# Graph attention with a feed-forward layer on one core: eight of sixteen chunk slots in a run-time loop, and steps reordered on three engines

## The chip, the cores and the metric

One core of a Trainium2 chip runs the kernel. The metric is the device time of one execution in microseconds (us). The engines are named as in the profile: PE (TensorE), DVE (VectorE), ACT (ScalarE), POOL (GpSimd) and SP (SyncE, which here only issues transfers). PEld is the weight load of PE, and a trailing q (PEldq, DVEq) is the sequencer of an engine, which handles waits, branches and registers.

## What is computed

N = M = 4096 rows, D = 128 columns, all float32:

```
e   = input1 @ a1 + (input2 @ a2).T          # input1 = layernorm(x)
e   = where(e > 0, e, 0.2 * e)
att = softmax(where(adj > 0, e, -9e15), axis=1)
att = 0.1 * att * sum(adj, axis=1) + 0.9 * adj
x   = x + att @ input2
x   = x + layernorm(x) @ weight.T + bias
```

`adj` is a 4096 x 4096 matrix of zeros and ones.

## The kernel before

The rows of x are worked on in 16 chunks of 256 (two tiles of 128). For each chunk the kernel brings 2 MB of `adj` (as bfloat16, four transfers of 512 KB, one a quarter) into one of four buffers `adj_b`, and PE multiplies three things of 32 column blocks each: the raw `adj` by `w_y` (into `acc_y`, called `y_product` or `y_quarter`), the mask `plus` (edges with e > 0) by `w_u` (into `acc_u`), and the mask `minus` (the other edges) by `w_v` (into `acc_v`). A tile takes 32 matmuls for each of the three, so a chunk takes 192.

**The engines' programs are written out by hand**, each for itself, and they meet at counting semaphores. A chunk c has a "slot" on every engine:

- ACT computes the sign tests of the next chunk (`sign_tests(c + 1, q)`, four quarters q, line 449, eight instructions each) into `steep`, which has two halves. It takes the `acc_u` sums out of PSUM (`numerator`, line 462), and it makes two copies: `copy_spread(c + 2)` (line 472) brings a row of per-node scores out of PSUM, and `copy_turned(c - 1)` (line 478) the transposed, normalised rows. An `exps` (line 457) stands behind quarter 3. In slot 1 the order is: quarters 0 and 1, both numerators, the two copies, quarters 2 and 3. From slot 2 on the copies come last.
- DVE makes the masks of the next chunk from `adj` and `steep` (`masks(c + 1, q)`, lines 757 and 760), the epilogues of the two tiles (lines 790 to 814), `post_start` (the moments of the finished rows, line 821), `post_end` (normalising them, line 829), and the statistics of a later chunk (`pre_start(c + 2)`, lines 739 to 747). In slot 0 the masks of quarters 1 to 3 stand last, right ahead of `post_start(0)`. From slot 1 on the epilogue of the second tile stands between them.
- POOL has in iteration c: `post(c - 1)` (the reciprocal root, lines 374 and 377, for which `post_end` waits, then two adds), `row_sums(c + 2)`, then `load_adj(c + 4)` (four transfers issued, line 334, once `y_done` and `minus_ready` tell that the buffer is free), then `factors(c + 2)`.
- PE has, in slot c, the products of `plus` and `minus`, then a small product `spread(c + 2)` (line 579), `turn(c - 1)` (the transpose, line 568), `y_product(c + 2, 0)`, `linear(c - 1)` (the feed-forward product, line 593) and `y_product(c + 2, 1)`. `linear(c - 1)` waits for both ACT copies of the slot: `copy_turned(c - 1)` by `xnt_ready` and `copy_spread(c + 2)` by `s1_ready`.

Ahead of slot 0 the weights are made. ACT computes `bd` (line 512) from `bd_arg`, and per quarter the values of v (`value_v`, line 503, eight instructions), their high halves (`high_v`, line 494), those of u (`high_u`, line 488), and the sign tests of chunk 0. DVE makes the low halves between the masks of chunk 0, and POOL makes `d_lifted` (line 390, `bd` times 4096) and other columns. At the very end every engine jumps over a general path that these inputs don't need (a taken branch, line 702 on PE). All 16 slots are unrolled in the program. The only lines that a sentence can't replace are the orders and the waits of the small product:

```
order = [0, 1, "first", "second", 2, 3, "copies"] if c == 0 else \
    [0, 1, "first", "second", "copies", 2, 3] if c == 1 else \
    [0, 1, "first", 2, 3, "second", "copies"]

def linear(n):
    pe.wait_ge(xnt_ready, n + 1)
    pe.wait_ge(s1_ready, min(n + 4, CHUNKS))
```

Of the kernel before, what the change touches and what calls it, by code (L numbers as in the profile page):

```python
# [41 lines left out]
def gnn_ffn(nc, x, adj, in2, a1, a2, w_t, bias, s1_rows, out):  # L42
    with ExitStack() as ctx:  # L43
# [187 lines left out]
        def run_slots(slot):  # L231

            for c in range(CHUNKS):
                slot(c, c % BUFS)

        def landed(n, b):

            return 16 * (n // 2 + 1)

        def adj_in(n, f):  # L240

            return 16 * (n // BUFS + 1)

        def inner(c):

            return c >= 1

        def ahead(c, k):

            return c + k < CHUNKS  # L250
# [73 lines left out]
        def _(pool):  # L324
# [13 lines left out]
            def row_sums(n, b):  # L338

                wait_apart(pool, pre_moments, TILES * (n + 1))  # L340
                nc.gpsimd.tensor_scalar(pre_var[:, :], pre_mv[:, :, 1], EPS, None,  # L341
                                        ALU.add).then_inc(pre_pool, 1)
                pool.wait_ge(pre_pool, PRE * n + 1)
                nc.gpsimd.tensor_tensor(pre_rstd[b][:, :], pre_var[:, :], neg_half[:, :],  # L344
                                        ALU.pow).then_inc(pre_pool, 1)
                pool.wait_ge(pre_pool, PRE * n + 2)
                pool.wait_ge(pre_scaled, n + 1)
                if n >= 2:
# [92 lines left out]
        def _(act):  # L441
            def sign_tests(n, q, b):

                h = q % 2
                if q >= 2 or n >= 1:
                    act.wait_ge(plus_ready, 4 * n + q - 1)
# [6 lines left out]
            def exps(n, b):  # L453
                act.wait_ge(pre_pool, PRE * (n + 1))
                if n >= 2:
# [9 lines left out]
            def copy_spread(n, b):  # L465

                act.wait_ge(s1_spread, n + 1)
                if n >= 2:
# [22 lines left out]
            def high_v(q):  # L491

                act.wait_ge(v_val, q + 1)
                nc.scalar.activation(w_v[:, q * QJ:(q + 1) * QJ, 0, 0:D], val_v[q % 2], ACT.Copy,
                                     scale=WSCALE).then_inc(v_high, 1)

            def value_v(q):
# [3 lines left out]
                for k in range(QJ):  # L501
                    jt = q * QJ + k
                    ins = nc.scalar.activation(val_v[q % 2][:, k, :], in2_f[:, jt, :], ACT.Copy,
                                               scale=bd[:, 1, jt:jt + 1])
                ins.then_inc(v_val, 1)

            copy_spread(0, 0)
            act.wait_ge(s2_signs, 1)
            act.wait_ge(s1_ready, 1)
            sign_tests(0, 0, 0)  # L510
            act.wait_ge(bd_arg_ready, 2)
            nc.scalar.activation(bd[:, :, :], bd_arg[:, :, :], ACT.Exp).then_inc(bd_ready, 1)
            act.wait_ge(bd_ready, 1)
            for q in range(QUARTERS):
                value_v(q)
                high_u(q)
                high_v(q)
                if q:
                    sign_tests(0, q, 0)
# [4 lines left out]
            def slot(c, f):  # L524
                b = f % 2
                def prepare(q):
# [6 lines left out]
                order = [0, 1, "first", "second", 2, 3, "copies"] if c == 0 else \  # L533
                    [0, 1, "first", "second", "copies", 2, 3] if c == 1 else \
                    [0, 1, "first", 2, 3, "second", "copies"]
                for step in order:
                    if step == "copies":
                        if ahead(c, 2):
                            copy_spread(c + 2, b)
                        if inner(c):  # L540
                            copy_turned(c - 1)
                    elif step == "first":
# [5 lines left out]
                    if step == 3 and ahead(c, 1):  # L548
                        exps(c + 1, 1 - b)

            run_slots(slot)
# [10 lines left out]
        def _(pe):  # L562
# [8 lines left out]
            def spread(n, b):  # L571

                pe.wait_ge(pre_pool, PRE * n + 3)
                if n >= 1:
                    pe.wait_ge(s1_ready, n)
                if n >= 4:
# [6 lines left out]
            def linear(n):  # L583
                pe.wait_ge(xnt_ready, n + 1)
                pe.wait_ge(s1_ready, min(n + 4, CHUNKS))
                if inner(n):
                    pe.wait_ge(out_ready, n)
                if n == RANGE_AT:
# [85 lines left out]
            def slot(c, f):  # L674
# [3 lines left out]
                if c == 1:  # L678
# [20 lines left out]
            run_slots(slot)  # L699
# [32 lines left out]
        def _(dve):  # L732
# [30 lines left out]
            def linear_part(n, t, b):  # L763
# [6 lines left out]
                if n >= 2:  # L770
# [62 lines left out]
            def finish(n, b):  # L833
                dve.wait_ge(ffn_done, n + 1)
                dve.wait_ge(x1b_ready, n + 1)
                if n >= 2:

                    dve.wait_ge(out_stored[b], 16 * (n // 2))
                if n == RANGE_AT:
# [73 lines left out]
            def low_v(q):  # L913
# [22 lines left out]
            low_y(2)  # L936
            dve.wait_ge(bd_ready, 1)
            value_u(0)
            low_y(3)
# [15 lines left out]
            def slot(c, f):  # L955
                b = f % 2
                if inner(c):
# [3 lines left out]
                    if c >= 2:  # L961
# [4 lines left out]
                if c == CHUNKS - 1:  # L966
# [6 lines left out]
                order = [0, "first", "second", 1, 2, 3] if c == 0 else \  # L973
# [12 lines left out]
            run_slots(slot)  # L986
# [138 lines left out]
```

## Time and profile before

| what | value |
|---|---|
| median of 3 runs | 394.79 us (393.51 to 394.89) |
| the profiled execution | 394.79 us |
| its span, first to last instruction | 393.0 us |
| outside the span | 1.8 us |
| busy: PE, DVE, ACT, POOL | 367.2, 311.6, 250.6, 128.2 us |
| share of PE in the chain that ended last | 89% |
| matmuls of 258 columns | 3072, of which 32 take 3.58 us on the chain |

The chain that ended last is followed back from the last instruction: at each step to what released it. Busy PE time is the sum of overlapping matmuls, so the chain's steps are the better measure of how fast PE goes. A number in brackets at the end of a timeline row is the idle time before the row, with what ended it.

### The profile page before, as it was taken

The page shows a single profiled execution, that of the slowest core. Times are in us where ns is not written, and L with a number is a line of the kernel's source. Part 1 is how long each engine was busy: PE and PEld are TensorE (multiplying, and loading weights), DVE is VectorE, ACT ScalarE, POOL GpSimd, SP SyncE. Part 2 cuts the span into 40 slices and gives each one's busy share as a digit, 9 for nine tenths or more (in the row PEclk, how much of TensorE's full clock was granted, in tenths as well). Part 3 has the DMA queues.
Part 4 walks back from the last instruction along what each step waited for, and adds up shares of the span by engine and source line. Part 5 has one row for each costly group of instructions (what it writes and reads, how often), then busy time and mean ns, then how long its engine had stood idle before and what let it go on. Part 6 is the DMA issues. An engine that isn't in the chain of part 4 may idle for free.

```text
span 393.0 us, 8864 instructions
## 1 busy us (share of the span) xinstructions
PE 367.2 (93%) x3237; PEld 319.4 (81%) x3237; DVE 311.6 (79%) x790; ACT 250.6 (64%) x638; POOL 128.2 (33%) x255
## 2 busy tenths in 40 slices
PE   0398999999999999999999999999999999999991
PEld 0277888888888888888888888888888888888881
DVE  3989889989995977959596886959598695959873
ACT  2797998797685673919376491928558291946100
POOL 1697141516250605033150604215060412400101
PEclk9999999999999999999999999999999999999996
DMA  7999997566674572909265381917447000000000
GB/s 200 242 213 214 220 186 161 109 135 124 145 139 103 103 154 44 211 17 175 67 128 131 66 189 18 196 56 140 104 88 169 15 13 15 3 1 15 15 0 30
DMA packets 17357, 42.81 MB, mean 109 GB/s; under 512 B 1936, under 2 KB 8608, under 8 KB 17312
## 3 DMA queue, kind: packets, MB, share of 16 engines
q0 software_dynamic: 9216, 33.56, 44.1%
q1 hardware_dynamic: 8096, 8.67, 7.0%
q8 instruction: 26, 0.43, 0.4%
q14 instruction: 19, 0.16, 0.1%
HBM read 73.66 MB, written 2.11 MB: 193 GB/s over the span
## 4 chain that ended last, share of the span: by engine, by line
PE 89%; DMA 7%; POOL 2%; DVE 1%; issue 0%; SPq 0%; POOLq 0%; ACT 0%; DVEq 0%
PE acc_u L599 29%; PE acc_v L599 29%; PE acc_y L599 26%; DMA adj_all<-adj 5%; PE small L593 2%; PE small L579 2%; DMA x_pre<-x 1%; PE turned L568 1%; POOL adj_all L334 1%; POOL pre_rstd L344 0%; POOLq L43 0%; POOL post_rstd L377 0%; DVE pre_st L739 0%; SPq L274 0%; DVE late L842 0%
## 5 line engine op out<-in xcount | busy, mean ns | idle before, releaser
L449 ACT ACTIVATE steep<-s_bc,steep_s 128x256 bf16<-128x256 f32 x512 | 208.0, 497 | 11.6 <-DVE plus L757 9.9
L599 PE MATMUL acc_y<-weights_y,adj_all 128*128 128x258 f16 x1024 | 121.9, 275 | 3.1 <-DMA adj_all<-adj 2.1
L599 PE MATMUL acc_v<-weights_v,minus 128*128 128x258 f16 x1024 | 120.3, 273 | 0.0
L599 PE MATMUL acc_u<-weights_u,plus 128*128 128x258 f16 x1024 | 120.3, 273 | 0.0
L599 PEld LDWEIGHTS acc_y<-weights_y,adj_all 128*128 128x128 bf16 x1024 | 100.2, 98 | 19.7 <-DMA adj_all<-adj 2.0
L599 PEld LDWEIGHTS acc_u<-weights_u,plus 128*128 128x128 bf16 x1024 | 99.7, 97 | 14.7
L599 PEld LDWEIGHTS acc_v<-weights_v,minus 128*128 128x128 bf16 x1024 | 99.8, 98 | 14.4
L757 DVE TENSOR_TENSOR plus<-adj_all,steep 128x2048 bf16<-128x2048 bf16 x64 | 78.5, 1227 | 2.5 <-ACT steep L449 2.5
L760 DVE TENSOR_TENSOR minus<-adj_all,plus 128x2048 bf16<-128x2048 bf16 x64 | 78.4, 1226 | 2.2
L462 ACT ACTIVATE num<-acc_u,ac 128x129 f32<-128x129 f32 x32 | 11.5, 363 | 104.8 <-PE acc_u L599 104.8
L374 POOL TENSOR_SCALAR post_var<-post_mv 128x2 f32<-128x2 f32 x16 | 3.4, 215 | 161.9 <-DVE post_mv L821 161.9
L772 DVE SCALAR_TENSOR_TENSOR lin<-acc_y,x_res 128x128 f32<-128x128 f32 x32 | 9.2, 289 | 46.1 <-PE acc_y L599 36.8
L334 POOL DMA_DIRECT2D adj_all<-adj x64 | 36.0, 583 | 0.4 <-issue 0.4
L384 POOL TENSOR_TENSOR late<-x,bias_bc 128x128 f32<-128x128 f32 x32 | 14.4, 467 | 51.9 <-DVE late L842 51.9
L579 PE MATMUL small<-ident,pre_s 128*128 128x128 f32 x64 | 10.3, 286 | 10.3 <-POOL pre_s L351 10.3
L579 PEld LDWEIGHTS small<-ident,pre_s 128*128 128x128 f32 x64 | 8.8, 198 | 10.5 <-issue 10.2
L363 POOL TENSOR_SCALAR ac_arg<-pre_h 128x2 f32<-128x2 f32 x16 | 14.2, 885 | 3.0 <-POOL pre_h L359 3.0
L795 DVE SCALAR_TENSOR_TENSOR num<-acc_v,ac,num 128x129 f32<-128x129 f32 x32 | 11.3, 353 | 3.8 <-PE acc_v L599 2.7
L829 DVE TENSOR_SCALAR late<-x,post_mv,post_rstd 128x128 f32<-128x128 f32 x32 | 12.2, 423 | 1.8 <-POOL post_rstd L377 1.7
L341 POOL TENSOR_SCALAR pre_var<-pre_mv 128x2 f32<-128x2 f32 x16 | 3.5, 221 | 28.8 <-DVE pre_mv L742 28.8
L799 DVE SCALAR_TENSOR_TENSOR num<-acc_v,ac,num 128x129 f32<-128x129 f32 x32 | 11.3, 353 | 1.1
L810 DVE SCALAR_TENSOR_TENSOR x<-num,zc,lin 128x128 f32<-128x128 f32 x32 | 11.3, 352 | 1.1
(78 smaller groups left out, 250.4 us busy)
## 6 DMA issues: line engine op xcount, KB each, us to landing
adj_all<-adj POOLq DMA_DIRECT2D x64, 512.0 KB, 9.4
plus<-in SPq DMA_DIRECT2D x4, 512.0 KB, 7.1
x_pre<-x SPq DMA_DIRECT2D x16, 128.0 KB, 6.2
x_res<-x SPq DMA_DIRECT2D x16, 128.0 KB, 6.3
out<-late SPq DMA_DIRECT2D x16, 128.0 KB, 1.7
s_rows<-s_bc SPq DMA_DIRECT2D x16, 1.0 KB
steep<-a SPq DMA_DIRECT2D x1, 64.0 KB, 3.4
a_bc<-a SPq DMA_DIRECT2D x1, 64.0 KB, 5.5
```

Of the source, the lines that this page charges most:

```text
L334: nc.gpsimd.dma_start(adj_b[n % BUFS][:, q * QJ:(q + 1) * QJ, :].rearrange("p a b -> p (a b)"), adj[n, q]).then_inc(adj_landed[n % BUFS][q ...
L363: nc.gpsimd.tensor_scalar(ac_arg[b][:, 0, :], pre_h[:, :], 1.0 - SLOPE, 0.0, ALU.mult, ALU.min).then_inc(pre_pool, 1)
L384: last_add = nc.gpsimd.tensor_tensor(x1_bias[:, t, :], x1[b][:, t, :], bias_bc[:, :], ALU.add)
L449: ins = nc.scalar.activation(steep[:, h, k, :], s1_bc[b][:, :], ACT.Relu, bias=steep_s2[:, jt:jt + 1], scale=STEEP)
L462: nc.scalar.activation(num[t][:, :], acc_u[t][:, 0:WC], ACT.Copy, scale=ac[b][:, 0, t:t + 1]).then_inc(num_ready, 1)
L579: ins = nc.tensor.matmul(spread_ps[:, cols(t)], pre_s1[b][:, t:t + 1].to_broadcast([P, P]), ident[:, :], start=True, stop=True)
L599: ins = nc.tensor.matmul(acc[:, 0:2 * WC], left[:, jt, cols(t)], right[:, jt, :, :].rearrange("p a b -> p (a b)"), start=(jt == 0), stop=( ...
L757: nc.vector.tensor_tensor(plus[b][:, qs, :], adj_b[f][:, qs, :], steep[:, q % 2, :, :], ALU.is_gt).then_inc(plus_ready, 1)
L760: nc.vector.tensor_tensor(minus[b][:, qs, :], adj_b[f][:, qs, :], plus[b][:, qs, :], ALU.subtract).then_inc(minus_ready, 1)
L795: nc.vector.scalar_tensor_tensor(out=num[t][:, :], in0=acc_v[t][:, 0:WC], scalar=ac[b][:, 2, t:t + 1], in1=num2[t][:, :], op0=ALU.mult, op ...
L799: nc.vector.scalar_tensor_tensor(out=num2[t][:, :], in0=acc_v[t][:, WC:2 * WC], scalar=ac[b][:, 2, t:t + 1], in1=num[t][:, :], op0=ALU.mul ...
L829: ins = nc.vector.tensor_scalar(xn[:, t, :], x1[b][:, t, :], post_mv[:, t, 0:1], post_rstd[:, t:t + 1], ALU.subtract, ALU.mult)
```

## The change

The edit does four things.

1. On ACT, PE and DVE the slots 4 to 11 are no longer unrolled. A loop of two passes over four slots runs them, and the numbers that the waits compare with are worked out in registers from the loop's counter. Slots 0 to 3 and 12 to 15 stay unrolled. POOL and SP stay unrolled throughout. The loop has no hint for its backward branch.
2. On ACT the copies of slot 1 stand behind quarters 2 and 3 of the sign tests, as in the other slots.
3. On POOL, `load_adj(c + 4)` with its two waits stands ahead of `post(c - 1)` and `row_sums(c + 2)`, and at the start `load_adj(0)` stands ahead of `row_sums(0, 0)`.
4. Ahead of slot 0, `bd` is computed before the first sign tests, `value_v` scales by `d_lifted` (so it waits for POOL's `lifted`, and later steps drop their own factor 4096), `high_v` stands ahead of `high_u`, and the sign tests of a quarter stand behind both. On DVE, `value_u(0)` stands ahead of `low_y(2)`.

```
-        def run_slots(slot):
-            for c in range(CHUNKS):
+        def run_slots(eng, slot):
+            for c in range(BUFS):
+                slot(c, c)
+            with eng.Fori(1, CHUNKS // BUFS - 1) as quad:
+                for k in range(BUFS):
+                    slot(BUFS * quad + k, k)
+            for c in range(CHUNKS - BUFS, CHUNKS):
                 slot(c, c % BUFS)
...
-            return 16 * (n // 2 + 1)
+            return 16 * (n // 2 + 1) if isinstance(n, int) else 8 * (n - b) + 16
...
-            row_sums(0, 0)
             pool.wait_ge(in2_landed[1], 16)
             load_adj(0)
+            row_sums(0, 0)
             load_adj(1)
...
             for c in range(CHUNKS):
                 b = c % 2
+                if c + BUFS < CHUNKS:
+                    pool.wait_ge(y_done, 2 * c + 2)
+                    pool.wait_ge(minus_ready, 4 * c + 4)
+                    load_adj(c + BUFS)
                 if c >= 1:
                     post(c - 1, 1 - b)
                 if c + 2 < CHUNKS:
                     row_sums(c + 2, b)
-                if c + BUFS < CHUNKS:
-                    pool.wait_ge(y_done, 2 * c + 2)
-                    pool.wait_ge(minus_ready, 4 * c + 4)
-                    load_adj(c + BUFS)
-                if c + 2 < CHUNKS:
                     factors(c + 2, b, False)
...
             copy_spread(0, 0)
+            act.wait_ge(bd_arg_ready, 2)
+            nc.scalar.activation(bd[:, :, :], bd_arg[:, :, :], ACT.Exp).then_inc(bd_ready, 1)
             act.wait_ge(s2_signs, 1)
             act.wait_ge(s1_ready, 1)
-            sign_tests(0, 0, 0)
-            act.wait_ge(bd_arg_ready, 2)
-            nc.scalar.activation(bd[:, :, :], bd_arg[:, :, :], ACT.Exp).then_inc(bd_ready, 1)
-            act.wait_ge(bd_ready, 1)
+            act.wait_ge(lifted, 1)
             for q in range(QUARTERS):
                 value_v(q)
+                high_v(q)
                 high_u(q)
-                high_v(q)
-                if q:
-                    sign_tests(0, q, 0)
+                sign_tests(0, q, 0)
...
-                order = [0, 1, "first", "second", 2, 3, "copies"] if c == 0 else \
-                    [0, 1, "first", "second", "copies", 2, 3] if c == 1 else \
-                    [0, 1, "first", 2, 3, "second", "copies"]
+                order = [0, 1, "first", "second", 2, 3] if isinstance(c, int) and c < 2 else \
+                    [0, 1, "first", 2, 3, "second"]
...
+                if ahead(c, 2):
+                    copy_spread(c + 2, b)
+                if inner(c):
+                    copy_turned(c - 1)
...
-                nc.vector.scalar_tensor_tensor(out=w_v[:, qs, 1, 0:D], in0=val_v[q % 2], scalar=WSCALE,
-                                               in1=w_v[:, qs, 0, 0:D], op0=ALU.mult,
-                                               op1=ALU.subtract).then_inc(v_low, 1)
+                nc.vector.tensor_tensor(w_v[:, qs, 1, 0:D], val_v[q % 2], w_v[:, qs, 0, 0:D],
+                                        ALU.subtract).then_inc(v_low, 1)
```

**ACT, slot 1.** The first row is the sign tests of quarters 0 and 1 of chunk 2, `num` are the numerators, `s1_bc1<-small` and `late<-turned` are the two copies, and `ac0` is `exps`. Before:

```order
L449 ACTIVATE steep<-s1_bc0,steep_s2 128x256 x16
L462 ACTIVATE num0<-acc_u0,ac1 128x129
L462 ACTIVATE num1<-acc_u1,ac1 128x129
L472 ACTIVATE s1_bc1<-small 128x256
L478 ACTIVATE late<-turned 128x256
L449 ACTIVATE steep<-s1_bc0,steep_s2 128x256 x16
L457 ACTIVATE ac0<-ac_arg0 128x6
```

With the change (the line numbers have moved by four):

```order
L453 ACTIVATE steep<-s1_bc0,steep_s2 128x256 x16
L466 ACTIVATE num0<-acc_u0,ac1 128x129
L466 ACTIVATE num1<-acc_u1,ac1 128x129
L453 ACTIVATE steep<-s1_bc0,steep_s2 128x256 x16
L461 ACTIVATE ac0<-ac_arg0 128x6
L476 ACTIVATE s1_bc1<-small 128x256
L482 ACTIVATE late<-turned 128x256
```

The two copies have moved behind 16 sign tests and the `exps`.

**POOL, iteration 1.** `post_var`, `post_rstd` and `late<-x1_0` are `post(0)`, the three `pre_` rows are `row_sums(3)`, and the four DMAs are `load_adj(5)`. Before:

```order
L374 TENSOR_SCALAR post_var<-post_mv 128x2
L377 TENSOR_TENSOR post_rstd<-post_var,neg_half 128x2
L384 TENSOR_TENSOR late<-x1_0,bias_bc 128x128 x2
L341 TENSOR_SCALAR pre_var<-pre_mv 128x2
L344 TENSOR_TENSOR pre_rstd1<-pre_var,neg_half 128x2
L351 TENSOR_TENSOR pre_s1_1<-pre_dot1,pre_rstd1 128x2
L334 DMA adj_all<-adj 128x2048 x4
```

With the change:

```order
L339 DMA adj_all<-adj 128x2048 x4
L379 TENSOR_SCALAR post_var<-post_mv 128x2
L382 TENSOR_TENSOR post_rstd<-post_var,neg_half 128x2
L389 TENSOR_TENSOR late<-x1_0,bias_bc 128x128 x2
L346 TENSOR_SCALAR pre_var<-pre_mv 128x2
L349 TENSOR_TENSOR pre_rstd1<-pre_var,neg_half 128x2
L356 TENSOR_TENSOR pre_s1_1<-pre_dot1,pre_rstd1 128x2
```

The four issues have moved from the end of these rows to their head, past `post(0)` and `row_sums(3)`.

## Rows read from the trace of the kernel before

**Rows 1.** The page, busy time, share of the span and instructions of each engine.

```profile
PE 367.2 (93%) x3237; PEld 319.4 (81%) x3237; DVE 311.6 (79%) x790; ACT 250.6 (64%) x638; POOL 128.2 (33%) x255
```

**Rows 2.** The chain that ended last in time order: start us, us, what.

```profile
13.97 21.00 DMA adj_all<-adj
...
77.86 0.45 PE small L593 x4
...
345.16 3.58 PE acc_y L599 x32
...
378.69 3.59 PE acc_v L599 x32
```

**Rows 3.** Timeline of ACT ahead of slot 0: start us, busy us, instruction, idle before.

```profile
9.35 1.06 ACT L483 ACTIVATE weights_y<-plus 128x1024 f16<-128x1024 f32 x1 [2.77 <-DMA plus<-in]
...
18.09 0.24 ACT L512 ACTIVATE bd<-bd_arg 128x64 f32<-128x64 f32 x1
...
22.80 2.43 ACT L503 ACTIVATE minus<-plus,bd 128x128 f32<-128x128 f32 x8
25.66 1.06 ACT L488 ACTIVATE weights_u<-minus 128x1024 f16<-128x1024 f32 x1 [0.43 <-DVE minus L900]
...
30.76 2.43 ACT L503 ACTIVATE minus<-plus,bd 128x128 f32<-128x128 f32 x8
...
44.78 3.29 ACT L449 ACTIVATE steep<-s_bc,steep_s 128x256 bf16<-128x256 f32 x8
```

**Rows 4.** Timeline of ACT in slot 1.

```profile
71.87 0.37 ACT L462 ACTIVATE num<-acc_u,ac 128x129 f32<-128x129 f32 x1 [0.52 <-PE acc_u L599]
74.11 0.38 ACT L472 ACTIVATE s_bc<-small 128x256 f32<-128x256 f32 x1 [1.86 <-PE small L579]
74.39 0.38 ACT L478 ACTIVATE late<-turned 128x256 f32<-128x256 f32 x1
74.65 6.49 ACT L449 ACTIVATE steep<-s_bc,steep_s 128x256 bf16<-128x256 f32 x16
```

**Rows 5.** Timeline of DVE ahead of slot 0 and in slots 0 and 1.

```profile
17.18 0.23 DVE L933 TENSOR_SCALAR bd_arg<-s,g_col 128x32 f32<-128x32 f32 x1
...
65.55 1.23 DVE L760 TENSOR_TENSOR minus<-adj_all,plus 128x2048 bf16<-128x2048 bf16 x1
...
68.18 0.90 DVE L829 TENSOR_SCALAR late<-x,post_mv,post_rstd 128x128 f32<-128x128 f32 x2
...
70.38 1.25 DVE L757 TENSOR_TENSOR plus<-adj_all,steep 128x2048 bf16<-128x2048 bf16 x1
```

**Rows 6.** Timeline of POOL ahead of slot 0 and in iteration 1.

```profile
10.06 4.51 POOL L334 DMA_DIRECT2D adj_all<-adj  x8
18.42 0.22 POOL L390 TENSOR_SCALAR d_lifted<-bd 128x32 f32<-128x32 f32 x1 [3.85 <-ACT bd L512]
...
67.12 0.21 POOL L374 TENSOR_SCALAR post_var<-post_mv 128x2 f32<-128x2 f32 x1 [10.30 <-DVE post_mv L821]
...
71.64 2.25 POOL L334 DMA_DIRECT2D adj_all<-adj  x4
```

**Rows 7.** Sequencer instructions by line: duration ns min/median/max, first and last start us.

```profile
L702 PEldq COMPARE_BRANCH  x1: 3639/3639/3639, 389.0 to 389.0; - x1
...
L553 ACTq COMPARE_BRANCH  x1: 45/45/45, 388.4 to 388.4; - x1
...
L623 PEldq EVENT_SEMAPHORE  x13: 51/51/51, 72.1 to 343.0; - x13
```

**Rows 8.** Transfers of x_pre, from issue to landing.

```profile
DMA to landing us min/median/max: 2.2/6.2/8.1
```

**Rows 9.** Who waited for whom, 60 to 330 us: total us, times, longest us.

```profile
DVE lin L772 <- PE acc_y L599: 29.5, 9, 3.3
```

**Rows 10.** PE by line and shape, 17.8 to 21 us: count, busy us, mean ns.

```profile
L599 PE MATMUL acc_y<-weights_y,adj_all 128*128 128x258 f16 x15 | 3.4, 419 | 1.1 <-DMA adj_all<-adj 1.1
```

**Rows 11.** Timeline of PE, the last transpose.

```profile
386.97 0.69 PE L568 MATMUL turned<-ident,late 128*128 128x128 f32 x2 [3.95 <-DVE late L829]
```

More of the change, by code:

```diff
@@ L347, in row_sums @@
                 pool.wait_ge(pre_scaled, n + 1)
-                if n >= 2:
+                if not isinstance(n, int) or n >= 2:
                     pool.wait_ge(ac_ready, n - 1)
@@ L444, in sign_tests @@
                 h = q % 2
-                if q >= 2 or n >= 1:
+                if q >= 2 or not isinstance(n, int) or n >= 1:
                     act.wait_ge(plus_ready, 4 * n + q - 1)
@@ L454, in exps @@
                 act.wait_ge(pre_pool, PRE * (n + 1))
-                if n >= 2:
+                if not isinstance(n, int) or n >= 2:
                     act.wait_ge(tile_left, 2 * n - 2)
@@ L467, in copy_spread @@
                 act.wait_ge(s1_spread, n + 1)
-                if n >= 2:
+                if not isinstance(n, int) or n >= 2:
                     act.wait_ge(steep_done, 4 * n - 4)
@@ L493, in high_v @@
                 act.wait_ge(v_val, q + 1)
[L494 to L495 removed]
+                nc.scalar.activation(w_v[:, q * QJ:(q + 1) * QJ, 0, 0:D], val_v[q % 2], ACT.Copy).then_inc(v_high, 1)
             def value_v(q):
@@ L530, in prepare @@
                         sign_tests(c + 1, q, 1 - b)
-                order = [0, 1, "first", "second", 2, 3, "copies"] if c == 0 else \
-                    [0, 1, "first", "second", "copies", 2, 3] if c == 1 else \
-                    [0, 1, "first", 2, 3, "second", "copies"]
+                order = [0, 1, "first", "second", 2, 3] if isinstance(c, int) and c < 2 else \
+                    [0, 1, "first", 2, 3, "second"]
                 for step in order:
[L537 to L542, printed above, removed]
+                    if step == "first":
                         numerator(c, 0, b)
@@ L573, in spread @@
                 pe.wait_ge(pre_pool, PRE * n + 3)
-                if n >= 1:
+                if not isinstance(n, int) or n >= 1:
                     pe.wait_ge(s1_ready, n)
-                if n >= 4:
+                if not isinstance(n, int) or n >= 4:
                     pe.wait_ge(out_ready, n - 3)
@@ L584, in linear @@
                 pe.wait_ge(xnt_ready, n + 1)
-                pe.wait_ge(s1_ready, min(n + 4, CHUNKS))
+                pe.wait_ge(s1_ready, n + 4 if not isinstance(n, int) else min(n + 4, CHUNKS))
                 if inner(n):
                     pe.wait_ge(out_ready, n)
-                if n == RANGE_AT:
+                if isinstance(n, int) and n == RANGE_AT:
                     pe.wait_ge(range_step, 5)
@@ L677, in slot @@
                     return
-                if c == 1:
+                if isinstance(c, int) and c == 1:
                     for q in range(QUARTERS):
@@ L697, in slot @@
                     y_product(c + 2, 1, (f + 2) % BUFS)
-            run_slots(slot)
+            run_slots(pe, slot)
             turn(CHUNKS - 1)
@@ L769, in linear_part @@
                 dve.wait_ge(y_done, g + 1)
-                if n >= 2:
+                if not isinstance(n, int) or n >= 2:
                     dve.wait_ge(tile_left, g - 3)
@@ L835, in finish @@
                 dve.wait_ge(x1b_ready, n + 1)
-                if n >= 2:
-                    dve.wait_ge(out_stored[b], 16 * (n // 2))
-                if n == RANGE_AT:
+                if not isinstance(n, int) or n >= 2:
+                    dve.wait_ge(out_stored[b], 16 * (n // 2) if isinstance(n, int) else 8 * (n - b))
+                if isinstance(n, int) and n == RANGE_AT:
                     dve.wait_ge(outside_summed, 1)
@@ L960, in slot @@
                             linear_part(c + 1, t, 1 - b)
-                    if c >= 2:
+                    if not isinstance(c, int) or c >= 2:
                         finish(c - 2, b)
@@ L965, in slot @@
                     pre_start(c + 2, b)
-                if c == CHUNKS - 1:
+                if isinstance(c, int) and c == CHUNKS - 1:
                     for q in range(QUARTERS):
@@ L971, in slot @@
                     dve.wait_ge(v_low, QUARTERS)
-                order = [0, "first", "second", 1, 2, 3] if c == 0 else \
+                order = [0, "first", "second", 1, 2, 3] if isinstance(c, int) and c == 0 else \
                     [0, 1, "first", 2, 3, "second"]
@@ L984, in slot @@
                     finish(c - 1, 1 - b)
-            run_slots(slot)
+            run_slots(dve, slot)
             last = CHUNKS - 1
```

12 lines of the change are left out of this document (6 added, 6 removed).

## The prediction

> **What bounds the kernel now.** I read the page's busy times first, then the chain that ended last, then the timelines of ACT, DVE and POOL around the places where the chain could be cut. PE is busy for 93% of the span [rows 1], and the chain says more: the last piece on it that isn't PE is a transfer of `adj` that runs from 13.97 for 21.00 us, to 34.97. From then to 382.3 (378.69 + 3.59) every step of the chain is a PE step with no gap: 32 matmuls take 3.58 us in each [rows 2]. So the kernel is a head of 35 us, bound by transfers, then 347.3 us of PE without a stall, then a tail of some 11 us that the change doesn't touch. Two things follow. Nothing that speeds up ACT, DVE or POOL behind 35 us can gain time. And whatever stops PE once, for any time, is paid in full, since there is no idle time on PE to take it up. The question is only which waits of PE become late.
>
> The sum is made against the profiled execution, 394.79 us (span 393.0 and 1.8 outside it), which is also the median of the three runs.
>
> **The head.** The first `adj` transfers are issued from 10.06 [rows 6], and with the change they need only the second quarter of in2, which had landed by 9.35 [rows 3]. They start at best 0.7 us earlier. The end of the head is the landing of the eighth, and I take a gain of 0 there, with 0.7 as the bound: the later four are now issued behind `row_sums(0, 0)`, not earlier, and the next term will show that PE meets a later wait which doesn't move with the head. So a PE that is early only waits longer there.
>
> **The weights ahead of slot 0.** `bd` can now start when `bd_arg` is there, at 17.18 + 0.23 = 17.41 [rows 5], not at 18.09. From the start of `bd` to the end of `d_lifted` passed 18.42 + 0.22 − 18.09 = 0.55 us [rows 3, 6], so ACT starts `value_v(0)` near 18.05. Behind it stand four groups of value, two halves and sign tests. One group took 30.76 − 22.80 = 7.96, less 0.43 idle, so 7.53 us [rows 3]. Four of them and one copy (0.28, 74.39 − 74.11) [rows 4] are 30.4, which ends at 48.45. Before, the last sign tests ended at 44.78 + 3.29 = 48.07 [rows 3], with one group of sign tests ahead of `bd`. The low halves on DVE come a little later too, but each group of sign tests covers them. The masks of chunk 0's last quarter and all that DVE does up to the masks of chunk 1 come 0.4 us later. PE has over 2 us in hand there, so this alone costs nothing.
>
> **POOL, iteration 1.** `load_adj(5)` waits for the last mask of chunk 1, made by DVE at 65.55 + 1.23 = 66.78 [rows 5], now 67.2. Four issues take 2.25 us [rows 6]. In slot 0 the moments that `post(0)` waits for come right behind that same mask, so POOL is in its issues when they arrive. `post(0)` started at 67.12 [rows 6] and now starts near 69.5. From there to `post_end(0)` on DVE passed 68.18 − 67.12 = 1.06 us [rows 5, 6], so DVE stands until 70.55 where it went on at 68.18: 2.4 us late. Behind it on DVE are the statistics of chunk 3 and the first mask of chunk 2, which ends 3.45 us after `post_end` starts (70.38 + 1.25 − 68.18) [rows 5]: at 74.0, not at 71.63. From slot 1 on the second epilogue lies between the last mask and the moments, which is longer than the four issues, so later iterations hide the same move.
>
> **ACT, slot 1.** Both numerators are through at 72.24 [rows 4]. Before, the copies came next (they waited 1.86 us for PE's small product) and were done at 74.77, well ahead of `linear(0)`, which PE reaches at 77.86 [rows 2]. Now quarters 2 and 3 stand ahead. Quarter 2 waits for the first mask of chunk 2, at 74.0 as above. Sixteen tests take 6.39 us (6.49 busy, less the overlap), `exps` 0.1 and the two copies 0.66 (74.77 − 74.11) [rows 4]. They end at 74.05 + 6.39 + 0.1 + 0.66 = 81.2. PE waits from 77.86 to 81.25: **3.4 us**. Of this, 1.5 would be there if POOL's order had not changed (72.24 + 6.39 + 0.1 + 0.66 = 79.4), and 1.9 comes from the two moves together. Behind this place the other engines are late by less than PE, and the copies of slot 2 and later stood last already, so it happens once.
>
> **The loop.** The registers cost nothing on PE as long as its sequencer runs ahead. It does: the wait at line 623 is handled at 343.0, and its matmul starts at 345.16, 2.2 us later [rows 2, 7]. DVE waits up to 3.3 us for PE in each slot [rows 9], which covers its own registers and branch, and ACT idles longer. The backward branch of PE is the open cost, since no trace of before has one. The nearest rows are the taken branches at the end: on PE 3639 ns, on ACT 45 ns [rows 7]. PE's jumped over the general path (135 matmuls, each with its weight load, so some 270 instructions), ACT's over ten. The backward branch on PE goes back over four slots of 198 matmuls with their loads, nearly 1,600 instructions, so I take PE's value. The 2.2 us of lead hide part of it: 3.6 − 2.2 = **1.4 us**, once. The lower bound is 0 (the target is still held near the engine). It could not gain, since PE has nothing to gain in that stretch. For the upper bound, the branch falls into a time when `adj` is in flight. Transfers of x took between 2.2 us alone and 6.2 us in such company [rows 8]. The same 4 us more would make it 7.6 − 2.2 = 5.4 us.
>
> The Trainium skill (page "Runtime: NRT & Kernel Launch", section "Instruction fetch mechanics") says that a taken branch to a page of code which isn't in the current window of two pages forces a fetch before execution goes on. The row of 3639 ns agrees with that rule, and by it the backward branch stalls. The same skill (page "Advanced Engine Details and Errata", section "Control Flow Timing") has about 108 ns for a compare and branch. By that figure the sum would be 398.2, as in the second case below.
>
> **The sum.** 394.8 + 0 (head) + 3.4 (slot 1) + 1.4 (branch) = 399.6 us.
>
> **The rivals.**
>
> *The loop is free.* If the branch costs 2.2 us or less, PE's lead hides it: 394.8 + 3.4 = 398.2 us. For it: ACT's 45 ns. Against it: PE's own row.
>
> *More than that is lost.* Either the fetch meets the `adj` traffic (up to 5.4 in place of 1.4: 403.6), or PE's clock falls while it waits in slot 1. At the start, PE took its first matmuls at 419 ns and 0.214 us apart (3.4 us by 16), half the speed of the 0.112 of later (3.58 / 32) [rows 2, 10]. Some 16 of them at that rate cost 1.6 us more. In the tail PE stood for 3.95 us and its next two instructions took 0.69 us [rows 11]; a wait of 3.4 is near to that, but shorter. With it the sum is 401.2.
>
> *The moves are hidden.* The 3.4 us is a difference of chains on three engines. It vanishes if PE reaches `linear(0)` over 3 us later, or ACT gets through sooner, by an order that I have misread. Then 394.8 to 396.2 remain.
>
> *Faster.* Earlier `adj` transfers could shorten the head, and the new order gives DVE's stalls back. This decides only if slot 1 loses under 0.7 us, because the head can't give more than that, with at most 1.1 us more from PE's first wait for `adj` [rows 10]: 394.8 − 0.7 − 1.1 = 393.0, which a run on the low side would bring under the bound of 0.5%.
>
> **How the numbers follow.** The forecast as summed: 0.40. Loop free: 0.27. More lost: 0.20. Hidden: 0.10. Faster: 0.03. The likeliest is 399.6. From 397.2 (loop free, slot 1 a us smaller) to 402.8 the range holds the first two cases and most of the third, and leaves out some 0.2. A measurement of this kernel tells a change of about 0.5% (2 us) from none. Slower than 396.8 are the first three cases, 0.87; within 0.5% is the fourth, 0.10; faster 0.03.
>
> **What the profile would show.** Right in slot 1: on the chain, `small L593` of `linear(0)` stands some 3.4 us later, ahead of it a wait of PE for ACT's copy `late`, DVE's `post_end(0)` waits some 2 us for POOL's `post_rstd`, and ACT's last 16 tests stand between numerators and copies. Right in the loop: PE has one gap at the end of slot 7, near 221 us, with nothing but issue as its cause, and a COMPARE_BRANCH of microseconds on PE's sequencer, and none on ACT or DVE that reaches PE. Wrong would be a PE gap in every slot (registers or a semaphore that comes late), a head that ends before 34 us with no wait at `linear(0)`, or matmuls slower than 0.112 us apart behind 35 us.

## The result, and the profile after

| | before | with the change |
|---|---|---|
| median | 394.25 us (4 runs, 393.51 to 394.89) | 408.02 us (4 runs, 406.33 to 408.90) |
| profiled execution | 394.79 us, span 393.0 | 405.57 us, span 403.7 |

The ratio is 1.034 (95% interval 1.030 to 1.039): 3.4% slower. The forecast was 399.6 with a range up to 402.8, so the sign was right and the size was missed by 8.4 us. The profiled execution is 2.5 us under the median. Its mean granted clock is 0.989, that of the four timed runs 0.984 and three times 0.980, so PE ran at half its clock for longer in these; no trace of one of them shows where. The sums below first explain the 10.8 us of the profiled execution, then the rest.

The busy times on the page of the change, to be read beside [rows 1]:

```profile
PE 368.8 (91%) x3237; PEld 319.9 (79%) x3237; DVE 311.4 (77%) x790; ACT 251.2 (62%) x638; POOL 152.0 (38%) x255
```

PE, DVE and ACT do what they did. Only POOL is busier, by 24 us, which comes up at the end. The time went into standing. The chain that ended last, in time order, shows where [rows 2]:

```profile
82.18 0.27 ACT s_bc L476
82.45 0.28 ACT late L482
82.77 0.71 PE small L592 x4
83.48 3.58 PE acc_y L598 x32
...
218.91 3.58 PE acc_y L598 x32
222.49 4.18 issue
226.67 5.39 PE acc_u L598 x32
232.06 3.57 PE acc_v L598 x32
...
389.85 3.59 PE acc_v L598 x32
```

There are two losses, and between them and behind them PE goes on at 3.58 us for 32 matmuls, as before. `linear(0)` starts at 82.77 in place of 77.86 and takes 0.71 in place of 0.45, so the product behind it starts at 83.48 where before it was 77.86 + 0.45 = 78.31: 5.17 us. At the end of slot 7 PE stands for 4.18 us with nothing but "issue" as the cause, and then takes 5.39 us for 32 matmuls: 1.81 more than 3.58. Together 5.17 + 4.18 + 1.81 = 11.16, and the last product of all stands at 389.85 in place of 378.69, later by just 11.16. The tail is 0.5 us shorter.

The idle times of PE in the timeline of the change, up to slot 1, show what the first 5.17 are made of:

```profile
34.05 1.96 PE L598 MATMUL acc_y<-weights_y,adj_all 128*128 128x258 f16 x16 [0.45 <-DMA adj_all<-adj]
...
61.05 1.07 PE L598 MATMUL acc_u<-weights_u,plus 128*128 128x258 f16 x8 [1.19 <-DVE post_st L813]
...
75.66 0.71 PE L578 MATMUL small<-ident,pre_s 128*128 128x128 f32 x4 [1.02 <-POOL pre_s L356]
...
82.77 0.71 PE L592 MATMUL small<-wt_sb,late 128*128 128x128 f32 x4 [2.60 <-ACT late L482]
```

PE left the head 0.96 us sooner (34.05 in place of 35.01), then waited 1.19 us for the epilogue of chunk 0's second tile, 1.02 for POOL's row sums and 2.60 for ACT's copies. With the 0.96 taken off, these add up to 3.85. The rest of the 5.17 is smaller: each of the stops costs about 0.16 us more than its idle time, since otherwise PE's next instructions start while the last ones still end, and two short stops ahead of them, for the last mask of chunk 0 (50.85 us) and the first tile's epilogue (58.81 us), took 0.25 and 0.37. The longest wait is at the end of the copies' chain, on POOL, DVE and ACT:

```profile
68.72 2.25 POOL L339 DMA_DIRECT2D adj_all<-adj  x4 [10.21 <-DVE minus L759]
71.05 0.21 POOL L379 TENSOR_SCALAR post_var<-post_mv 128x2 f32<-128x2 f32 x1
```

```profile
66.94 1.23 DVE L759 TENSOR_TENSOR minus<-adj_all,plus 128x2048 bf16<-128x2048 bf16 x1
...
72.11 0.90 DVE L828 TENSOR_SCALAR late<-x,post_mv,post_rstd 128x128 f32<-128x128 f32 x2 [2.63 <-POOL post_rstd L382]
...
74.30 1.25 DVE L756 TENSOR_TENSOR plus<-adj_all,steep 128x2048 bf16<-128x2048 bf16 x1
```

```profile
72.89 0.37 ACT L466 ACTIVATE num<-acc_u,ac 128x129 f32<-128x129 f32 x1 [0.28 <-PE acc_u L598]
75.59 6.49 ACT L453 ACTIVATE steep<-s_bc,steep_s 128x256 bf16<-128x256 f32 x16 [2.33 <-DVE plus L756]
...
82.35 0.36 ACT L482 ACTIVATE late<-turned 128x256 f32<-128x256 f32 x1
```

It is the chain that the prediction had for the copies: the four issues of `load_adj(5)` stand ahead of `post(0)`, DVE's `post_end(0)` waits 2.63 us, ACT's tests wait 2.33 us for the first mask, and the copies come behind 16 tests. It arrives 1.5 us later than was worked out [rows 4 to 6].

The second loss by its own instruction, the branches of the loop (taken once, then fallen through), by line, with the duration in ns as min/median/max:

```profile
L235 ACTq COMPARE_BRANCH  x2: 40/42/45, 211.5 to 307.7; - x2
L235 DVEq COMPARE_BRANCH  x2: 50/59/68, 217.6 to 313.9; - x2
...
L235 PEldq COMPARE_BRANCH  x2: 83/3025/5967, 220.4 to 316.7; - x2
```

PE's taken branch lasts 5.97 us, from 220.4 to 226.4, where the general path's took 3.64 [rows 7]. Ahead of it the sequencer is 2.1 us in front of the array (222.49 − 220.4), and 5.97 less that is 3.9, near the 4.18 of standing. The registers are cheap: of the `ALU_OP` and `FUSED_REGOPS` of the loop on PE, lines 606, 619 and 572 take 32 to 51 ns each, and none is on the chain.

Around the branch, by stretches (busy time and count of PE, PEld, DVE, ACT and POOL, then the granted clock, the DMA share and GB/s):

```profile
220.00:222.00 2.00, 2.00 (x21) 1.74 (x19) 0.00 (x0) 0.00 (x0) 0.00 (x0) 1.00 1.03 207
...
224.00:226.00 2.00, 0.00 (x0) 0.00 (x0) 1.85 (x10) 0.00 (x0) 1.25 (x4) 1.00 1.04 207
226.00:227.00 1.00, 0.33 (x3) 0.31 (x4) 0.97 (x2) 0.00 (x0) 0.88 (x2) 1.00 1.01 205
227.00:228.00 1.00, 1.00 (x11) 0.82 (x10) 1.00 (x1) 0.00 (x0) 0.83 (x1) 0.92 0.99 245
228.00:231.00 3.00, 3.00 (x16) 2.10 (x15) 2.53 (x3) 0.00 (x0) 2.64 (x3) 0.50 0.06 14
231.00:232.00 1.00, 1.00 (x9) 0.85 (x8) 0.00 (x0) 0.00 (x0) 0.22 (x1) 0.87 0.07 16
232.00:233.00 1.00, 1.00 (x11) 0.87 (x9) 0.35 (x1) 0.90 (x3) 0.00 (x0) 1.00 0.00 0
```

The DMA share is full (1.03) when the branch starts to wait, and stays so until 228. The clock falls to half (1.2 GHz) shortly before 228, with the array at work again, and is back before 232. By these rows it is down for 3.4 us, which is most of the 1.81 lost behind the gap.

### The profile page after: what moved, and what is told of

It reads as the page before. It is cut to its first block, busy times and chain, and to the rows that moved or that the text cites. A ratio compares the mean times of both kernels' runs of the same rounds, so it can differ in the third digit from the quotient of the medians.

```text
span 403.7 us, 9169 instructions
## 1 busy us (share of the span) xinstructions
PE 368.8 (91%) x3237; PEld 319.9 (79%) x3237; DVE 311.4 (77%) x790; ACT 251.2 (62%) x638; POOL 152.0 (38%) x255
## 4 chain that ended last, share of the span: by engine, by line
PE 76%; ACT 11%; DVE 6%; issue 3%; DMA 2%; POOL 1%; SPq 0%; POOLq 0%; DVEq 0%; ACTq 0%
PE acc_u L598 25%; PE acc_v L598 25%; PE acc_y L598 22%; ACT steep L453 6%; ACT minus L506 2%; PE small L592 2%; DMA plus<-in 2%; PE small L578 1%; DVE plus L879 1%; DVE plus L756 1%; ACT weights_u L492 1%; PE turned L567 1%; ACT weights_v L498 1%; DVE minus L759 1%; POOL adj_all L339 0%
## 5 line engine op out<-in xcount | busy, mean ns | idle before, releaser
L598 PE MATMUL acc_u<-weights_u,plus 128*128 128x258 f16 x1024 | 122.1, 275 | 5.6 <-issue 4.2
L364 POOL TENSOR_SCALAR pre_h<-pre_s,g_col 128x2 f32<-128x2 f32 x16 | 33.4, 2089 | 3.3 <-POOL pre_s L356 3.2
L368 POOL TENSOR_SCALAR ac_arg<-pre_h 128x2 f32<-128x2 f32 x16 | 16.3, 1019 | 3.0 <-POOL pre_h L364 3.0
L794 DVE SCALAR_TENSOR_TENSOR num<-acc_v,ac,num 128x129 f32<-128x129 f32 x32 | 11.3, 353 | 7.3 <-PE acc_v L598 6.4
L592 PE MATMUL small<-wt_sb,late 128*128 128x128 f32 x64 | 10.5, 289 | 3.1 <-ACT late L482 3.1
L789 DVE SCALAR_TENSOR_TENSOR num<-acc_u,ac,num 128x129 f32<-128x129 f32 x32 | 11.1, 347 | 2.3 <-ACT num L466 2.3
```

The source lines that it names most:

```text
L364: nc.gpsimd.tensor_scalar(pre_h[:, :], pre_s1[b][:, :], g_col[:, 0:1], None, ALU.add).then_inc(pre_pool, 1)
L368: nc.gpsimd.tensor_scalar(ac_arg[b][:, 0, :], pre_h[:, :], 1.0 - SLOPE, 0.0, ALU.mult, ALU.min).then_inc(pre_pool, 1)
L592: ins = nc.tensor.matmul(ffn_ps[:, cols(t)], xn_t[:, cols(t)], wt_sb[:, :], start=True, stop=True)
L598: ins = nc.tensor.matmul(acc[:, 0:2 * WC], left[:, jt, cols(t)], right[:, jt, :, :].rearrange("p a b -> p (a b)"), start=(jt == 0), stop=( ...
```

## The experiments

The theory at this point: slot 1 costs what the chain above says, and the loop costs one late fetch of code on PE, longer in the company of `adj` traffic, and long enough to bring the clock down. The rivals are a cost spread over the loop (registers, waits), a cost of the branch wherever it stands, and ACT or DVE being late at the loop's edge.

### First: the loop out, the loop alone, the hint, and PE out of the loop

`unrolled`, all moves and no loop:

```
-            with eng.Fori(1, CHUNKS // BUFS - 1) as quad:
+            for quad in range(1, CHUNKS // BUFS - 1):
```

> The change with its loop unrolled again (slots 4 to 11 written out), the three moves kept. Theory: slot 1 alone costs about 5.2 us (linear(0) of PE at 82.77 in place of 77.86, its end 5.17 late), the loop the rest. So 394.2 + 5.2 less 0.5 in the tail, 399 us, with no gap of PE behind 83 us. Rival 1: the registers and waits inside the loop cost something spread out, and the moves less than 3 us: 396 to 397. Rival 2: the 2.5 us by which the timed runs of the change lie over its profiled one come from slot 1 (PE's clock falling there in most runs): 401 to 402.

`loop_only`: the kernel before with that loop, and none of the moves.

> The kernel before with the loop over slots 4 to 11 alone, all three moves undone. Theory: the backward branch of PE costs a fetch of code, which takes 3.6 us when no adj transfer is in flight. With POOL's order of before none is in flight at that place (215 to 219 us of the trace of before), and PE's sequencer is 2.2 us ahead, so PE stands 1.4 us, and its clock stays: 395.6 us. Rival: the branch costs 6 us wherever it stands: PE stands 4 us and takes 32 matmuls at half the clock, 400 to 402 us.

`hint`, the change with

```
-            with eng.Fori(1, CHUNKS // BUFS - 1) as quad:
+            with nc.Fori(1, CHUNKS // BUFS - 1, engines=[eng.engine], hint_back_edge=True) as quad:
```

> The change with a prefetch hint for the backward branch at the head of each pass, on all three engines. Theory: the cost is the late fetch of code alone, so the hint takes away the gap at 222 us and the slow matmuls behind it: as unrolled, 399 us. Rival: the branch itself, or the refill of PE's queue, costs that time: 405 to 408 us as before the hint.

`pe_unrolled`, the change with

```
+            if eng is nc.tensor:
+                for n in range(BUFS, CHUNKS - BUFS):
+                    slot(n, n % BUFS)
+            else:
                 with eng.Fori(1, CHUNKS // BUFS - 1) as quad:
```

> The change with the loop on ACT and DVE, while PE's slots 4 to 11 are written out. Theory: the branches of ACT and DVE and their registers are covered (45 and 68 ns in the trace), so only PE's loop costs: as unrolled, 399 us. Rival: a late ACT or DVE at the loop's edge is what PE waited for at 222 us: 403 us and over.

| kernel | median | to before (394.29) | ratio, 95% interval |
|---|---|---|---|
| unrolled | 400.85 | +6.6 | 1.018 (1.014 to 1.021) |
| loop_only | 397.08 | +2.8 | 1.007 (1.004 to 1.009) |
| hint | 400.74 | +6.4 | 1.016 (1.013 to 1.019) |
| pe_unrolled | 400.91 | +6.6 | 1.016 (1.014 to 1.019) |

The loop's part of the loss is gone in three ways: by writing it out on all engines, on PE alone, or by the hint. So it is the code fetch of PE's branch. The registers, and the branches of ACT and DVE, cost nothing that stands out of the scatter of 1 to 2 us in these runs; a closer test follows with `loop_hint_before`. With the hint the same branch, by line:

```profile
L235 PEldq COMPARE_BRANCH  x2: 90/178/267, 221.8 to 312.1; - x2
```

Alone, the loop costs less than half of what it costs in the change. Its trace has the branch and the gap behind it as

```profile
L235 PEldq COMPARE_BRANCH  x2: 83/1807/3531, 216.1 to 308.3; - x2
```

```profile
219.87 3.75 PE L609 MATMUL acc_u<-weights_u,plus 128*128 128x258 f16 x32 [1.75 <-issue]
```

with a DMA share of 0.03 there, and the clock at 1.00. That is the 3.6 less 2.2 of the prediction, a little more. The median lies 1.5 us over what was expected, though. In this profile the eighth `adj` transfer also landed 0.8 us late; whether the loop has a part in that is tested below.

`unrolled`, `hint` and `pe_unrolled` came out 1.7 to 1.9 us over the expected 399. The runs of `unrolled` fall in two groups, and the mean granted clock goes with them: 399.6 and 399.9 us at 0.993 and 0.991, twice 401.8 us at 0.989 and 0.987. The profiles show a cause. In `unrolled`'s, `linear(0)` takes 0.71 us and the clock stays:

```profile
82.00:84.00 2.00, 1.53 (x13) 1.40 (x14) 1.97 (x3) 1.95 (x6) 0.00 (x0) 1.00 0.24 56
```

In `hint`'s, the wait is the same 2.60 us, but

```profile
82.73 1.22 PE L592 MATMUL small<-wt_sb,late 128*128 128x128 f32 x4 [2.60 <-ACT late L482]
```

```profile
82.00:84.00 2.00, 1.27 (x6) 1.14 (x7) 1.97 (x3) 1.95 (x8) 0.00 (x0) 0.58 0.11 15
84.00:86.00 2.00, 2.00 (x12) 1.46 (x11) 1.97 (x2) 2.00 (x7) 0.00 (x0) 0.57 0.35 117
```

With a stand of 2.60 us the clock falls in one execution and not in another of nearly the same program. The two spans are 399.7 and 398.1 us; 0.26 of these 1.6 us is there already at `linear(0)` (82.73 and 82.47), so the fall costs some 1.4.

### Second: the parts of slot 1, and traffic at the branch

`unrolled_copies`, from `unrolled`: ACT's copies of slot 1 back behind `numerator(c, 1)`.

```
                     elif step == "second":
                         numerator(c, 1, b)
+                        if early:            # slot 1
+                            copies()
...
```

> All moves of the change, no loop, but ACT's two copies of slot 1 back behind the numerators. Theory: PE then never waits for ACT in slot 1, it only reaches linear(0) late by its own waits (1.2 us for an epilogue, 1.0 for POOL's small product, less 0.95 won in the head). Worked out: small product at 75.4, linear(0) at 75.4 + 0.45 + 0.22 + 3.58 = 79.7 in place of 77.86, so +1.8: 396.1 us, and PE's clock stays. Rival: the late chain of DVE and POOL sets the copies too, and PE waits for ACT all the same: 399 us and over.

`unrolled_pool`, from `unrolled`: POOL's iterations as before.

```
-                if c + BUFS < CHUNKS:
-                    pool.wait_ge(y_done, 2 * c + 2)
-                    pool.wait_ge(minus_ready, 4 * c + 4)
-                    load_adj(c + BUFS)
                 if c >= 1:
                     post(c - 1, 1 - b)
                 if c + 2 < CHUNKS:
                     row_sums(c + 2, b)
+                if c + BUFS < CHUNKS:
...
```

> All moves of the change, no loop, but POOL's iterations in the order of before (post, row sums, then the loads); load_adj(0) stays first at the start. Theory: DVE no longer stands for post_rstd, so ACT's sign tests start right behind the numerators, at 73.2, and the copies end at 73.2 + 6.39 + 0.1 + 0.66 = 80.35, 2.4 us behind the 77.9 at which PE reached linear(0) before. PE stands 1.5 us, too short for the clock: 394.3 + 2.5 + 0.3 = 397.1 us. Rival: POOL's order is of no matter and the copies alone cost it: 399 to 401 us, as with the order of the change.

`unrolled_weights`, from `unrolled`: the part ahead of slot 0 on ACT and DVE (`bd`, `value_v`, `high_v`, `value_u(0)`) as before.

> All moves of the change, no loop, but the weights ahead of slot 0 in the order of before. Theory: the last sign tests of chunk 0 end 1.3 us sooner, and the whole chain of DVE, POOL and ACT with them: linear(0) at 81.4, 3.6 us later than before, as the record had it. PE itself is earlier too, so it stands about 3.2 us, and its clock falls in most runs: 398.2 without, 399.8 with the fall. Rival: the 1.4 us of the weights are covered, and nothing changes: 400.9 us as with all moves.

`loop_early_loads`, from `loop_only`:

```
...
+                if c >= 2:
+                    load()       # the two waits and load_adj(c + BUFS)
                 if c >= 1:
                     post(c - 1, 1 - b)
                 if c + 2 < CHUNKS:
                     row_sums(c + 2, b)
...
+                if c < 2:
+                    load()
```

> The kernel before with the loop, and with POOL's loads ahead of post and row sums from iteration 2 on alone, so that adj transfers are in flight when PE branches back, while slot 1 is as before. Theory: the fetch takes 6 us in that company in place of 3.5, PE stands 4 us in place of 1.75, and takes its next 16 matmuls at half the clock: 397.1 + 2.3 + 1.8 = 401.2 us. Rival: the long fetch of the change has another cause (the place of the code, or chance): 397 us, as the loop alone.

| kernel | median | to before (394.00) | ratio, 95% interval | expected |
|---|---|---|---|---|
| unrolled_copies | 396.96 | +3.0 | 1.007 (1.004 to 1.010) | 396.1 |
| unrolled_pool | 397.49 | +3.5 | 1.009 (1.006 to 1.011) | 397.1 |
| unrolled_weights | 398.01 | +4.0 | 1.009 (1.006 to 1.012) | 398.2 or 399.8 |
| loop_early_loads | 401.27 | +7.3 | 1.021 (1.016 to 1.025) | 401.2 |

Each of the three moves has a part in the 6.6 us, and none is the whole of it: with any one put back, 3.0 to 4.0 us remain. With the copies back, PE waits 1.18 for the epilogue and 1.01 for the row sums, and for ACT not at all. With POOL back, the sum of the links holds to 0.2 us: the tests start right behind the numerators, and the wait is 1.4 us, after which `linear(0)` takes its usual 0.71:

```profile
73.04 6.48 ACT L454 ACTIVATE steep<-s_bc,steep_s 128x256 bf16<-128x256 f32 x16
```

```profile
80.21 0.71 PE L593 MATMUL small<-wt_sb,late 128*128 128x128 f32 x4 [1.44 <-ACT late L483]
```

Its four runs lie within 0.43 us (397.48 to 397.91). Those of `unrolled_weights`, whose trace has a wait of 2.60 us, spread over 3.5 us (397.34 to 400.88). Their mean granted clocks are 0.990 to 0.994 for `unrolled_pool`, and for `unrolled_weights` 0.993 and 0.992 in the two short runs, 0.988 and 0.987 in the two long ones. So the clock falls in some executions of the second, while nothing shows that it falls in the first.

`loop_early_loads` settles the branch. Slot 1 is as before there (`linear(0)` at 77.93), and only the time of the loads differs from `loop_only`:

```profile
L235 PEldq COMPARE_BRANCH  x2: 83/3065/6047, 215.3 to 311.6; - x2
```

```profile
221.65 5.33 PE L614 MATMUL acc_u<-weights_u,plus 128*128 128x258 f16 x32 [4.26 <-issue]
```

```profile
216.00:220.00 4.00, 1.39 (x13) 0.97 (x10) 2.30 (x10) 0.00 (x0) 0.90 (x2) 1.00 1.05 212
...
222.00:224.00 2.00, 2.00 (x12) 1.36 (x10) 2.00 (x2) 0.00 (x0) 1.93 (x1) 0.50 0.50 125
```

With `adj` in flight the same branch lasts 6.05 us where it lasted 3.53, PE stands 4.26 in place of 1.75, and the clock falls. The loss of the change at its branch is all there, in a kernel whose slot 1 is that of before.

### Third: the other direction, and what is left

`loop_hint_before`: `loop_only` with the hint. `after_pool_back`: the change with POOL's iterations as before. `before_head_load`: the kernel before with

```
-            row_sums(0, 0)
             pool.wait_ge(in2_landed[1], 16)
             load_adj(0)
+            row_sums(0, 0)
```

> The kernel before with the loop and the prefetch hint, no moves. The loop alone measured 2.8 us over before, of which its profile shows 1.75 as PE's standstill at the branch. Theory: the fetch is all that the loop costs, and the other us is scatter of the head (the eighth adj transfer landed 0.8 us later in that profile): 394.2 us, within 0.5 of before. Rival: registers, entry and waits of the loop cost about 1 us besides: 395.2 us.

> The change with its loop and its other moves, POOL's iterations alone in the order of before. Theory: both large losses shrink: slot 1 to that of unrolled_pool (397.5 us), and the branch falls into a time without adj traffic, so the fetch takes 3.5 us, PE stands 1.75 and keeps its clock: 399.3 us. Rival: the branch costs the same 6 us in this kernel: 403.5 us.

> The kernel before with one move: load_adj(0) ahead of row_sums(0, 0). Theory: the eighth adj transfer lands 0.95 us sooner, as in the change (34.05 in place of 35.01), PE loses some 0.3 of it again to the epilogue of tile 1 of chunk 0, and the rest lasts: 393.5 us, faster by 0.6. Rival: the transfers ahead are full anyway, and the gain of the change's profile was scatter: 394.2 us.

| kernel | median | to before (394.14) | ratio, 95% interval |
|---|---|---|---|
| loop_hint_before | 394.38 | +0.2 | 1.000 (0.999 to 1.002) |
| after_pool_back | 399.09 | +5.0 | 1.012 (1.010 to 1.014) |
| before_head_load | 393.93 | −0.2 | 0.999 (0.998 to 1.001) |

`after_pool_back` comes out at 399.1 where 399.3 was expected. Putting back one order on POOL takes 9 us off the change, because both losses shrink by it. Its branch takes 3.35 us, and

```profile
221.56 3.82 PE L599 MATMUL acc_u<-weights_u,plus 128*128 128x258 f16 x32 [1.57 <-issue]
```

`loop_hint_before` can't be told from before. The loop with its registers costs nothing measurable once the code is fetched in time, and the late head in the profile of `loop_only` (35.81) has no counterpart here (34.86). `before_head_load` can't be told from before either. In its profile the eighth transfer's matmuls start at 34.16, where before it was 35.01, so the profile has the gain and the timed runs don't. In seven of the nine profiles with the load first they start at 34.05 to 34.30, in the other two at 34.97 (`unrolled_copies`) and 35.94 (`unrolled_weights`); without it they start at 34.86 (`loop_hint_before`), 35.01 and 35.81 (`loop_only`), and in `loop_early_loads` they follow the seventh's without a wait, near 35.1. No kernel here beats the one before.

## Why the prediction was wrong, point by point

**What bounds the kernel** held: PE without a gap from 35 us on, so that every standing is paid in full. The two places of loss are the two that were named, and the profile is unchanged elsewhere.

**The head** (gain 0, bound 0.7): the profile of the change shows 0.96 us sooner, more than the bound, and most profiles with the load first show 0.7 or more. It won nothing in the change, since PE then waits in slot 1 for a chain that doesn't begin in the head; and made alone, in `before_head_load`, it gave a ratio of 0.999 (0.998 to 1.001). So 0 was right for the sum, and the bound was too small for the trace.

**The weights** were mis-sized, and a consequence was missed. The last sign tests of chunk 0 end at 49.46 (46.17 + 3.29), not at 48.45. ACT's values start at 18.82 where 18.05 was worked out, since the same `d_lifted` that took 0.22 us [rows 6] took 0.83 now. And "this alone costs nothing" was wrong. I looked at the masks, for which PE had over 2 us in hand, but not at the epilogues of chunk 0, which come later on the same chain. PE waited 1.19 us for one. Nor did the 2 us in hand at the masks hold: the tests were 1.4 us later than before and PE 0.96 sooner, so it waited 0.25 there. With the weights back (`unrolled_weights`) the loss to before is 4.0 us in place of 6.6. The wait for the epilogue is gone in that profile, but its head is 1.9 us later than the change's, which would hide it as well. `before_head_load`, with the weights of before and a head at 34.16, has none either:

```profile
58.31 1.95 PE L599 MATMUL acc_u<-weights_u,plus 128*128 128x258 f16 x16
```

**POOL, iteration 1**: the mechanism was right. Predicted was `post_end(0)` at 70.55, measured 72.11. 1.0 us of the difference is the chain ahead, and 0.5 is the first issue, which begins at 68.72 though the mask ended at 68.17 (66.94 + 1.23); `post_var` began 0.2 behind its releaser before. That POOL's row sums come late by this too, and hold PE's small product for 1.02 us, wasn't in the sum.

**ACT, slot 1**: the mechanism was right, 3.4 us was predicted and 4.9 measured (82.77 − 77.86). The 1.5 us are those of the two links ahead. The division was off as well. By it, 1.5 us should be left with POOL's order back and nothing with the copies back. The runs have 3.5 and 3.0 us left, because PE's waits for the epilogue and for the row sums were not in it.

**The branch** was the largest miss. The forecast took 3.64 − 2.2 = 1.4 us; the change lost 4.18 + 1.81 = 6.0. The fetch is 3.5 us with idle DMA queues, as the row had it, but the change itself moves the loads into the branch's time. The third part of the change sets the price of the first, and I priced the two apart. The text saw the traffic and gave it 5.4 us as an upper bound in a rival. The traffic's share of it was set too high, 4 us from the transfers of x where it measured 2.5 (6.05 less 3.53), but a wait of 4 us that brings the clock down was not in that bound, though the tail had the row for it [rows 11]. (PE has 202 matmuls in a slot, 192 and ten small ones, and not 198, which changes nothing.) That the cost is a fetch is borne out by 0.27 us for the same branch with the hint, beside 5.97, 6.05, 3.53 and 3.35 us without it. The Trainium skill (page "Runtime: NRT & Kernel Launch", section "Instruction fetch mechanics") says that a taken branch to code outside the current window of two pages has to wait for a fetch. The traces agree. The branches that needed no fetch took 40 to 90 ns. The Trainium skill (page "Advanced Engine Details and Errata", section "Control Flow Timing") has about 108 ns for a compare and branch, somewhat more than these traces show.

**The clock** in slot 1 was a rival, argued away by the tail's 3.95 us ("near to that, but shorter"). A row where the clock fell says that such a wait can bring it down, not that a shorter one can't. It fell after 2.60 in three of five profiles. The rivals "traffic" and "clock" were also treated as one or the other, and both came: traffic and clock at the branch, and the clock in slot 1 in some executions.

**The range** failed by this: the case "more is lost" needed 5.2 + 6.0 = 11.2 us for the profile alone, and was given at most 8.8. For the median, the parts add up: `unrolled` is 6.6 over before, and `loop_early_loads` 7.3, together 13.9 of the measured 13.8. So of the 8.4 us by which the forecast was missed, the branch had 5.8 (7.2 in place of 1.4) and slot 1 had 3.2 (6.6 in place of 3.4); the kernel before came out 0.5 under the 394.8 of the sum. The branch costs 7.3 in the timed runs and 6.1 by the spans of the profiles (399.1 less 393.0). Of the 1.2 us between, 0.8 is that the profiled execution of before, at 394.79, is longer than the median of 394.00 beside which `loop_early_loads` was timed. One of the four runs of `loop_early_loads` is at 404.3, with a mean granted clock of 0.981 where its profiled execution has 0.987. No trace of such a run was taken, so what happens in it stays open.

## What to carry to other kernels

Where one engine never stands, ask of each move not what it does but who will be later by it, and follow that chain to the next wait of the busy engine, over all engines and to its last consumer (the epilogue here, not the mask). Price the parts of a change together: a move that shifts transfers changes what a fetch, a wait or a branch costs at that time. A run-time loop over a body of many hundred instructions should carry a prefetch hint for its branch; with it the loop was free here.

## What the runs showed of the hardware that was not expected

- A taken branch of PE without a hint lasted 3.35 to 3.64 us with the DMA queues nearly idle and 5.97 to 6.05 with `adj` traffic, and the standing it causes can lower the clock on top.
- PE's clock fell with a stand of 2.60 us in three of five traces (0.50 to 0.59 granted from 82 to 84 us, and 1.00 in the other two), not after 1.44, 1.57 or 1.75 us, and with gaps of 3.9 to 4.3 us it fell each time, in some traces during the gap and in others up to about a microsecond into the work behind.
- A small POOL instruction can wait out two of DVE's masks: `pre_h` (line 364, 128 x 2 numbers) took 2089 ns on average in the change, while before its median was 344 ns (297 to 2208). The groups of the two pages differ by this above all:

```profile
L364 POOL TENSOR_SCALAR pre_h<-pre_s,g_col 128x2 f32<-128x2 f32 x16 | 33.4, 2089 | 3.3 <-POOL pre_s L356 3.2
```

The same group had 10.9 us before (678 ns on average), so it is 22.5 of POOL's additional 24 us, and none of it is on the chain behind slot 1, where POOL has time. What differs is the moment. In 13 of its 16 cases in the change, and in two before, it starts 0.2 us behind the start of a mask. Then it takes 2.2 us and ends when the next mask does. In ten cases before, it starts 1.1 us behind the start of a mask and takes 0.33 to 0.35. In slot 1 of the change a mask starts at 75.59 us and the next ends at 77.95:

```profile
75.81 2.21 POOL L364 TENSOR_SCALAR pre_h<-pre_s,g_col 128x2 f32<-128x2 f32 x1 [0.21 <-POOL pre_s L356]
```

In slot 1 of before a mask starts at 72.81:

```profile
73.90 0.33 POOL L359 TENSOR_SCALAR pre_h<-pre_s,g_col 128x2 f32<-128x2 f32 x1
```

Whether the cause is the two engines' common access to memory was not tested.
